# First edge stage of a two-layer graph network in pairs of steps, with float32r parts in place of bfloat16 parts

**Trace summary.** The page is one execution under the profiler, slowest core; times in us unless marked ns, Lnnn a source line. Parts: engine busy times, 40 slices in busy tenths (PEclk is TensorE's granted clock), DMA queues, the critical chain, the costliest instruction groups (busy, mean ns, idle before and its releaser), DMA issues. The chain is left out here.

```text
span 1891.5 us, 38934 instructions
## 1 busy us (share of the span) xinstructions
PE 1625.1 (86%) x8652; PEld 951.8 (50%) x8716; DVE 1347.0 (71%) x3234; ACT 612.0 (32%) x1684; POOL 683.7 (36%) x753
## 2 busy tenths in 40 slices
PE   3979999999999999997999799966777777777771
PEld 1434444444444444443455588854544555445550
DVE  5568888888888888887244422237887787787888
ACT  0544454445544454443122112222212212222210
POOL 2034444444444444441000100027655555555630
PEclk9989999999999999998999889976878677877886
DMA  5245565555555555554200024443322222322341
GB/s 175 92 122 154 140 155 146 139 146 151 141 141 153 145 140 156 145 138 131 76 0 1 1 92 138 138 130 101 93 79 75 78 74 74 82 73 73 86 47 54
DMA packets 177879, 202.12 MB, mean 107 GB/s; under 512 B 68149, under 2 KB 140281, under 8 KB 177273
## 3 DMA queue, kind: packets, MB, share of 16 engines
q0 software_dynamic: 43008, 133.54, 26.0%
q1 hardware_dynamic: 131368, 61.29, 12.1%
q10 hardware_dynamic: 3408, 6.29, 0.9%
HBM read 171.60 MB, written 29.43 MB: 106 GB/s over the span
## 5 line engine op out<-in xcount | busy, mean ns | idle before, releaser
L599 POOL DMA_INDIRECT G<-A_table,ixr x336 | 321.5, 957 | 417.3 <-DVE hb L635 387.1
L1155 POOL DMA_INDIRECT G<-L_table,ixr x336 | 333.9, 994 | 222.7 <-PE pw L1391 137.6
L1391 PE MATMUL pw<-G,ohf 128*128 128x264 f32 x672 | 297.8, 546 | 103.9 <-DVE G L1203 69.8
L740 PE MATMUL pp<-hb,oh 128*128 128x512 f32 x672 | 343.0, 592 | 1.2
L635 DVE TENSOR_TENSOR hb<-pz,G 128x512 f32<-128x512 f32 x336 | 231.9, 690 | 79.4 <-PE pz L734 73.9
L729 PE MATMUL pz<-w1e,ep 128*128 128x512 bf16 x966 | 267.3, 380 | 3.3 <-ACT ohT L680 1.2
L734 PE MATMUL pz<-B,ohT 128*128 x987 | 268.5, 380 | 0.0
L644 DVE TENSOR_TENSOR agg<-agg,pp 128x512 f32 x336 | 228.0, 679 | 18.8 <-issue 15.8
L1391 PEld LDWEIGHTS pw<-G,ohf 128*128 128x128 f32 x672 | 132.8, 245 | 157.7 <-issue 71.7
L685 ACT ACTIVATE hb<-hb 128x512 f32<-128x512 f32 x336 | 208.9, 622 | 3.1 <-DVE hb L635 2.9
L729 PEld LDWEIGHTS pz<-w1e,ep 128*128 128x128 bf16 x1008 | 98.7, 98 | 141.5 <-issue 98.0
(11 more groups left out here) (204 smaller groups left out, 2010.2 us busy)
## 6 DMA issues: line engine op xcount, KB each, us to landing
ef<-in_efT SPq DMA_DIRECT2D x340, 64.0 KB, 3.2
L_table<-row SPq DMA_DIRECT2D x20, 1056.0 KB, 4.6
meta_b<-in_meta SPq DMA_DIRECT2D x352, 2.0 KB, 2.0
G<-A_table,ixr POOLq DMA_INDIRECT x336, 3.4
G<-L_table,ixr POOLq DMA_INDIRECT x336, 2.8
A_table<-Ab ACTq DMA_DIRECT2D x20, 256.0 KB, 2.0
xTs<-in_xT SPq DMA_DIRECT2D x1, 2560.0 KB
xs<-in_x SPq DMA_DIRECT2D x1, 2560.0 KB, 19.3
```

The source lines that it names most:

```text
L599: pool.indirect_dma_start(G[:, j % GR, :], None, A_dram, bass.IndirectOffsetOnAxis(ap=ixr[:, j:j + 1], axis=0)).then_inc(g_in[j % GR], 16)
L740: mm(pp[:, j % 2, :], oh[:, j % 8, :], hb[:, j % 4, :], start=True, stop=True).then_inc(p_made, 1)
L1155: pool.indirect_dma_start(G[:, b, j, :], None, T_dram, bass.IndirectOffsetOnAxis(ap=ixr[:, b, j:j + 1], axis=0)).then_inc(g_in[b][j], 16)
L1391: mm(pw[:, j % 2, 0:ROW], ohf[:, 1 - b, j, :], G[:, 1 - b, j, :], start=True, stop=True).then_inc(s["summed"], 1)
```

**Old kernel.**

| what | value |
|---|---|
| timed runs | 1893.0, 1893.81, 1898.7 us |
| span of the profiled execution | 1891.5 us (the profile gives no other time of it) |
| PE busy over the span | 1625.1 us, 86% |
| DVE busy | 1347.0 us, 71% |
| ACT busy | 612.0 us, 32% |
| POOL busy | 683.7 us, 36% |
| mean granted TensorE clock | 0.905 of full speed |
| DMA traffic | 202.12 MB, mean 107 GB/s |

**Reference program.**

```python
edge_input = jnp.concatenate([node_features[src_idx], node_features[tgt_idx], edge_features], axis=-1)   # 256 + 256 + 64
h = jax.nn.relu(edge_input @ W1 + b1)                                                                # 512
messages = h @ W2 + b2
aggregated = jax.ops.segment_sum(messages, tgt_idx, num_segments=NUM_NODES)
g = jax.nn.relu(jnp.concatenate([node_features, aggregated], axis=-1) @ W3 + b3)
node_update = g @ W4 + b4
return node_features + node_update
...
x = _layernorm(x + _L0_gnn_ref(...))
x = _layernorm(x + _L1_gnn_ref(...))     # relational attention: gather, softmax by target, segment sum of 8 heads x 32
```

**Change tried.** In the first edge stage a unit of work becomes a pair of steps of the same node tile, 256 edges, so each tile's edges are filled up to a multiple of 256 and the 336 steps become 352 (176 pairs, 22 groups), in the second edge stage as well. Edge features, B, their weights and the relu's output are each held as two float32r parts, a rounded one and the rest, where features and B were three bfloat16 parts and the relu's output plain float32. A pre-activation of one step is four float32r matmuls; the segment sum of a pair is four float32r matmuls into one PSUM tile, added to `agg` once. A new VectorE operation (`low_part`) makes the rest of the relu's output. Edge features are split by one ScalarE and one VectorE operation per chunk. The gathered tile G is overwritten by the sum, read by relu and `low_part`, and free after the latter. The transposed node features and the node features are loaded (again) at the start of the node update and not kept during the edge stage; the type mask is made in one operation after it. In the second edge stage two matmuls of a pair add into one PSUM tile, and `agg` is added to once per pair. Loads of edge metadata and features are issued per pair.

```diff
+PU = U // 2
 GU = 16
-STEPS = -(-(-(-E // P) + NT) // GU) * GU
+PAIRS = (E + (2 * P - 1) * NT) // (2 * P)
+STEPS = -(-2 * PAIRS // GU) * GU
...
         l0_edges = whole.enter_context(ExitStack())
-        m.w1e = sb(l0_edges, "w1e", [P, 2, HID], BF16)
-        m.B = sb(l0_edges, "B", [P, NT, 3, HID], BF16)
+        m.w1e = sb(l0_edges, "w1e", [P, 2, HID], F32R)
...
             ixr = sb(ctx, "ixr0", [P, U], U32)
-            ep = sb(ctx, "ep", [P, 3, 2, CE * P], BF16)
-            er = sb(ctx, "er", [P, CE * P])
-            oh = sb(ctx, "oh0", [P, 8, P])
-            ohT = sb(ctx, "ohT0", [P, 4, P], BF16)
-            hb = sb(ctx, "hb", [P, 4, HID])
-            pt = psum(ctx, "pt", [P, 2, 512])
-            pz = psum(ctx, "pz", [P, 2, HID])
+            ep = sb(ctx, "ep", [P, 2, CE * P], F32R)
+            oh = sb(ctx, "oh0", [P, U, P], F32R)
+            ohT = sb(ctx, "ohT0", [P, 8, P], F32R)
+            hb = sb(ctx, "hb", [P, 2, 2, 2, HID], F32R)
+            pt = psum(ctx, "pt", [P, 2, 4, P])
+            pz = psum(ctx, "pz", [P, 4, HID])
...
                         dve.scalar_tensor_tensor(m.tab_ix[:, at], meta_b[:, :, 2], float(NP), meta_b[:, :, 0], ALU.mult, ALU.add
                                                  ).then_inc(prep, 1)
-                        dve.tensor_tensor(m.emask[:, at, :], meta_b[:, :, 2].unsqueeze(2).to_broadcast([P, U, R]),
-                                          m.iota_r[:, :].unsqueeze(1).to_broadcast([P, U, R]), ALU.is_equal).then_inc(prep, 1)
+                        dve.tensor_copy(m.typ[:, at], meta_b[:, :, 2]).then_inc(prep, 1)
                         dve.wait_ge(prep, (it + 1) * 3)
...
-                    def one_hot(it, j):
-                        if j == 11:
+                    def one_hots(it, k):
+                        if k == 4:
                             prepare(it + 1)
-                        wait_step(dve, p_made, it, j, ago=8)
-                        dve.tensor_scalar(oh[:, j % 8, :], m.iota[:, :], m.dl[:, bass.ds(it * U + j, 1)], None,
+                        if k % 2:
+                            return
+                        wait_pair(dve, p_made, it, k, ago=PU - 1)
+                        dve.tensor_tensor(oh[:, 2 * k:2 * k + 4, :], m.iota[:, :].unsqueeze(1).to_broadcast([P, 4, P]),
+                                          m.dl[:, bass.ds(it * U + 2 * k, 4)].unsqueeze(2).to_broadcast([P, 4, P]),
                                           ALU.is_equal).then_inc(oh_made, 1)
 
-                    def add_rows(it, j):
-                        wait_step(dve, z_made, it, j)
-                        dve.wait_ge(g_in[j % GR], (it * 2 + j // GR + 1) * 16)
-                        wait_step(dve, p_made, it, j, ago=4)
-                        dve.tensor_tensor(hb[:, j % 4, :], pz[:, j % 2, :], G[:, j % GR, :], ALU.add).then_inc(z_summed, 1)
-
-                    def accumulate(it, j):
-                        if j == 0:
+                    def add_rows(it, k):
+                        wait_pair(dve, z_made, it, k)
+                        for j in (2 * k, 2 * k + 1):
+                            dve.wait_ge(g_in[j % GR], (it * 2 + j // GR + 1) * 16)
+                        at = 2 * k % GR
+                        dve.tensor_tensor(G[:, at:at + 2, :], pz[:, k % 2 * 2:k % 2 * 2 + 2, :], G[:, at:at + 2, :], ALU.add
+                                          ).then_inc(z_summed, 1)
+
+                    def low_part(it, k):
+                        at = 2 * k % GR
+                        wait_pair(dve, h_high, it, k)
+                        dve.scalar_tensor_tensor(hb[:, k % 2, 1, :, :], G[:, at:at + 2, :], 0.0, hb[:, k % 2, 0, :, :],
+                                                 ALU.max, ALU.subtract).then_inc(h_made, 1)
+
+                    def accumulate(it, k):
+                        if k == 0:
                             load_row(dve, regs, m.nt_i, it)
-                        nt = dve.snap(regs[j], min_val=0, max_val=NT - 1)
-                        wait_step(dve, p_made, it, j)
-                        wait_step(dve, p_added, it, j, ago=1)
+                        nt = dve.snap(regs[2 * k], min_val=0, max_val=NT - 1)
+                        wait_pair(dve, p_made, it, k)
+                        wait_pair(dve, p_added, it, k, ago=1)
                         a = m.agg[:, bass.ds(nt, 1), :].rearrange("p o n -> p (o n)")
-                        dve.tensor_tensor(a, a, pp[:, j % 2, :], ALU.add).then_inc(p_added, 1)
...
-                    def less_e0(it, c):
-                        dve.wait_ge(e0_made, it * (U // CE) + (c + 1))
-                        if not isinstance(it, int) or it + c > 0:
-                            dve.wait_ge(e_split, it * (U // CE) + c)
-                        dve.tensor_tensor(er[:, :], chunk_of(c), ep[:, 0, c % 2, :], ALU.subtract).then_inc(e_rest, 1)
-
...
-                    def copy_low(it, c):
-                        dve.tensor_copy(ep[0:ED, 2, c % 2, :], ep[0:ED, 0, c % 2, :]).then_inc(e_low, 1)
-
-                    def last_parts(it, c):
-                        dve.wait_ge(e_low, it * (U // CE) + (c + 1))
-                        dve.wait_ge(e1_made, it * (U // CE) + (c + 1))
-                        dve.tensor_tensor(ep[ED:P, 2, c % 2, :], er[ED:P, :], ep[ED:P, 1, c % 2, :], ALU.subtract
+                        dve.tensor_tensor(a, a, pp[:, k % 2, :], ALU.add).then_inc(p_added, 1)
+
+                    def low_of_edges(it, c):
+                        dve.wait_ge(e_high, it * (U // CE) + (c + 1))
+                        dve.tensor_tensor(ep[ED:P, c % 2, :], chunk_of(c)[ED:P, :], ep[ED:P, c % 2, :], ALU.subtract
                                           ).then_inc(e_split, 1)
 
-                    def split_next(it, j):
-                        if j % CE == 1:
...
-                            last_parts(it, j // CE + 1)
+                    def split_next(it, k):
+                        if k % 2:
+                            low_of_edges(it, k // 2 + 1)
 
                     prepare(0)
-                    less_e0(0, 0)
-                    copy_low(0, 0)
-                    last_parts(0, 0)
-                    run_skewed(dve, [(one_hot, 0), (accumulate, 5), (add_rows, 2), (split_next, 0)])
+                    low_of_edges(0, 0)
+                    run_skewed(dve, [(one_hots, 0), (accumulate, 5), (add_rows, 2), (split_next, 0), (low_part, 3)])
...
-                    def copy_turned(it, j):
-                        wait_step(act, turned, it, j)
-                        wait_step(act, z_made, it, j, ago=4)
-                        nc.scalar.activation(ohT[:, j % 4, :], pt[:, j % 2, 0:P], ACT.Copy,
-                                             accum_out=m.degs[:, bass.ds(it * U + j, 1)]).then_inc(ohT_made, 1)
-
-                    def relu(it, j):
-                        wait_step(act, z_summed, it, j)
-                        nc.scalar.activation(hb[:, j % 4, :], hb[:, j % 4, :], ACT.Relu).then_inc(h_made, 1)
-
-                    def first_part(it, c):
-                        for j in range(CE):
-                            if c < U // CE:
-                                act.wait_ge(ef_in[c * CE + j], (it + 1) * 16)
+                    def copy_turned(it, k):
+                        if k % 2:
+                            return
+                        for i in range(4):
+                            j = 2 * k + i
+                            if i == 0:
+                                act.wait_ge(turned, it * (U // 4) + (k // 2 + 1))
+                                wait_pair(act, z_made, it, k, ago=3)
+                            last = nc.scalar.activation(ohT[:, j % 8, :], pt[:, k // 2 % 2, i, :], ACT.Copy,
+                                                        accum_out=m.degs[:, bass.ds(it * U + j, 1)])
+                        last.then_inc(ohT_made, 1)
+
+                    def relu(it, k):
+                        at = 2 * k % GR
+                        wait_pair(act, z_summed, it, k)
+                        wait_pair(act, p_made, it, k, ago=2)
+                        nc.scalar.activation(hb[:, k % 2, 0, :, :], G[:, at:at + 2, :], ACT.Relu).then_inc(h_high, 1)
+
+                    def high_of_edges(it, c):
+                        for k in range(2 * c, 2 * c + 2):
+                            if k < PU:
+                                act.wait_ge(ef_in[k], (it + 1) * 16)
                             else:
-                                act.wait_ge(ef_in[j], (it + 2) * 16)
-                        if not isinstance(it, int) or it * U + (c - 1) * CE > 0:
-                            act.wait_ge(z_made, it * U + (c - 1) * CE)
-                        nc.scalar.activation(ep[:, 0, c % 2, :], chunk_of(c), ACT.Copy).then_inc(e0_made, 1)
-
-                    def second_part(it, c):
...
-                    def turn(it, j):
-                        wait_step(pe, oh_made, it, j)
-                        wait_step(pe, ohT_made, it, j, ago=2)
```

(175 more changed lines are left out.)

82 lines of the change are left out of this document (32 added, 50 removed).

**Outcome.** The kernel now needs 3.6% more time.

The kernel became slower: 1963.44 us (median of 4 runs) against 1894.38 us before (4 runs, one more than those above), a ratio of 1.0363 with a 95% interval of 1.0346 to 1.0379. The profiled execution spans 1962.1 us.

A forecast was written before the change was run, and what follows sets the result against it. The prediction took TensorE to bound the first edge stage before the change and VectorE to set its pace after. In sum 1893.8 - 73 (first edge stage) - 25 (second) - 8 (setup) + 10 (reloads) = 1798 us, range 1730 to 1860.

The forecast's parts named there:

- overlap and waits about cancel: First edge stage: VectorE's operations sum to 3.9 us per pair, taken as the pace; 176 pairs take 686 us, gaining some 73.
- TensorE's work: First edge stage: float32r matmuls costing what bfloat16 ones do, at most 3.8 us per pair, 2.9 less overlap, against 4.52 before.
- The strongest way to slower: First edge stage: float32r matmul at 0.51 us, 5.2 us of PE per pair, stage 915, kernel about 2020; slower in all 0.08.
- a milder loss: First edge stage: with PE waiting for VectorE its clock may fall too; no size given; slower in all 0.08.
- The 71% and the clock of 0.76: Second edge stage before the change: PE busy share and granted clock, cited as grounds that the first stage's clock may fall.
- The smaller terms: Outside the first edge stage: second edge stage gains about 25 us, setup some 8, reloading node features costs about 10.
- the sum of gains: Whole kernel: gains of 73, 25 and 8 us less a cost of 10, from 1893.8 to 1798 us.

**Why the prediction was wrong.**

The forecast was 1798 us, faster, with a range of 1730 to 1860; the measured time is 1963.4 us, slower by 3.6%. The main cause is a wait that the forecast did not see. In each iteration of eight pairs VectorE prepares the next 16 steps from edge metadata, and the change put this at the fifth pair, while the loads that bring the metadata can start only when GpSimd has copied the old indices out of the same buffer, and GpSimd copies them only when the last gathered rows of the preceding iteration are free. VectorE stood there some 7 us in each of 22 iterations, 153.6 us in all. With nothing but the preparation moved to the last pair the kernel took 1775.8 us, 187.6 us less and 0.9365 of the time before.

- **The step that failed: "overlap and waits about cancel".** With these words the forecast took the sum of the durations of VectorE's operations, 3.9 us per pair, for the pace. The operations do give that pace where nothing stops them: two pairs take 7.5 us in the undisturbed part of an iteration, and with the preparation moved eight pairs take 30.4 us, 3.8 per pair (the stage 678 us, 686 forecast). As made, an iteration took 39.5 us, 4.9 per pair. The sum counted work and never asked what a buffer waits for. The diff had both signs: the preparation goes from the twelfth of 16 steps to the ninth, and the gathered rows come free after the low part and no longer after the addition. The profile before held the time to compare with: 19.1 us from index copy to preparation.
- **The late release counts too.** With the sum put into a tile of its own, so that the gathered rows come free after the addition, and the preparation left where the change put it, the kernel took 1827.8 us and the wait fell to 40.3 us over the run. With the preparation one pair earlier still it took 2037.6 us and waited 214.5 us. That a slot of the loop is now two steps long also moves the release of the rows closer to the preparation; no run shows that part by itself.
- **Right in kind, short in size: TensorE's work.** A pair was put at 2.9 us, from the time of bfloat16 matmuls. With the preparation moved, 106 pairs in 400 us had TensorE busy for 356.9, 3.4 us per pair, against 4.52 before. The float32r matmuls of the pre-activation start 0.23 us apart (0.47 for two); they are not as dear as the float32 matmul before (1.02 us), and VectorE, busy 94% of the stage in that run, sets the pace. The strongest way to slower that was named, a float32r matmul at half the price of a float32 one, did not occur.
- **The clock, named as a milder loss, fell as a result.** TensorE's mean granted clock in the first edge stage was 0.89 with the wait and 0.99 without it, with the same matmuls. Behind these waits it read 0.50 for some microseconds and added to them: a microsecond of wait cost about 1.2 us of time. The 71% and the clock of 0.76 that the forecast read for the second edge stage are from 1240 to 1880 us, which takes in the end of the stage ahead of it; the stage itself had TensorE busy 76% (426 of 561 us) at 0.78. The argument stays the same.
- **The smaller terms held.** The second edge stage gained 32 us where 25 were expected (561 to 529 with one more group; its 28.1 us per group were the middle of the stage, and over the whole of it a group took 26.7 before and 24.0 after), setup 5 where 8 were, and the node update with its reloads lost 6 where 10 were.

So the sum of gains was about right for a pipeline that flows: without the wait the kernel comes out 22 us below the forecast. The outcome turned on one misplaced dependency.

**What to carry to other kernels.**

When a skewed loop is regrouped, list for every buffer who frees it and who needs it refilled, and measure in the old trace how long the refill takes from the freeing to the landing. A place that was safe as the twelfth of 16 steps is not safe as the fifth of eight pairs if the freeing moved later at the same time. A sum of busy times gives the pace of the loop only after each such distance has been checked, and a tiny operation with a long idle time ahead of it is the first line to look for in the trace. The Trainium skill, in "DMA: Bandwidth & Descriptors", section "Rules for kernel authors", says to issue a DMA early and to wait on its semaphore late; this case's trace agrees: waiting three slots later for the same loads took 187.6 us off.

**What the runs showed of the hardware.**

A short load is not short end to end. Eight metadata loads of 4 KB took 4.45 us to issue from one queue and landed 2.5 us (median) after issue, with 16 loads of 2 KB at 8.31 us to issue and 2.0 us to landing before the change. So pairing about halved the issue time, but the remaining 7 us had no work of VectorE left to hide behind: the first load went out at 473.75 us, and VectorE had been ready to prepare since 473.43.

The granted clock of TensorE took a gap of 7.4 us hard: matmuls right behind it ran at nearly half speed (1.12 us against 0.60 for four transposes, at a clock of 0.50 from 482 to 485 us), and the clock was back at 1.00 from 486 us. Gaps of 1.8 us went either way: with the sum in a tile of its own, a gap of 1.83 us that ended at 453.06 us left the clock at 1.00, and one of 1.85 us that ended at 485.18 us was followed by 0.50 up to 488 us. In the run without the waits the mean clock of the first edge stage was 0.99, with PE busy 598 of 678 us.
